# Dense jobs of a fused transformer layer issued in two parts over two slots, at new places

### Which function is being tuned?

```
x = x + attn(layernorm(x))      # 16 heads, each with two softmax maps of depth 8
    q, k = rope(x @ Wq.T), rope(x @ Wk.T); v = x @ Wv.T
    o = softmax(q1 k1 * s) @ v - lam * softmax(q2 k2 * s) @ v
    attn = rms_norm(o) * gamma * (1 - LAMBDA_INIT) @ Wo.T
x = x + ffn(layernorm(x))       # silu(x w1q) * (x w3q) @ w2q, weights in {-s, 0, s}
```

### Which lines change?

The jobs QK, V, OP, A, B and DN are issued in two parts: the first half of their products in the slot before their own, the second in it. Banks are no longer given out in turn but by a small plan that takes the bank that is free first. All dense jobs but OT and MT get new places, and with them the rope operations, casts and the second layer norm. The value products are issued as before. SyncE writes the parts of k a stage later, and GpSimd starts a layer norm of the same slot ahead of the output normalisation. In the round after the last batch both parts run in one slot.

```diff
-PV_SLOTS = (0, 2, 4, 6)
...
-X1T_AT = (7, 8)
-QK_AT = (9, 11, 13, 15)
-AT_AT = (18, 19)
-OP_AT = (21, 23)
-X2T_AT = (31, 33)
-A_AT = (35, 39, 43, 47, 53, 59)
-B_AT = (37, 41, 45, 51, 55, 61)
-DN_AT = (3, 4, 5, 6)
-V_AT = (29, 62)
+X1T_AT = (8, 9)
+QK_AT = (12, 14, 16, 18)
+AT_AT = (19, 20)
+OP_AT = (23, 25)
+X2T_AT = (31, 32)
+A_AT = (37, 41, 45, 49, 53, 57)
+B_AT = (39, 44, 47, 52, 55, 60)
+DN_AT = (1, 3, 5, 7)
+V_AT = (28, 30)
 LN1_AT = (1, 3, 4)
-LN2_AT = (23, 27, 28)
-ROPE_AT = {13: (0, 6), 18: (6, 11), 20: (11, 14), 24: (14, 16)}
-CAST_AT = {18: (0, 1), 24: (2, 3)}
+LN2_AT = (25, 28, 28)
+ROPE_AT = {16: (0, 6), 22: (6, 11), 30: (11, 14), 37: (14, 16)}
+CAST_AT = {21: (0, 1), 36: (2, 3)}
...
-ORDER = [job for t in sorted(JOBS) for job in JOBS[t]]
-BANK = {job[1:]: n % 2 for n, job in enumerate(ORDER)}
+IN_TWO = ("QK", "V", "OP", "A", "B", "DN")
+BUSY = {"AT": 2, "X2T": 2, "A": 2}
+
+
+def pieces_at(t, i):
+
+    if i >= B:
+        return [job + (part,) for job in jobs_at(t, i) for part in range(2)]
+    first = [job + (0,) for job in jobs_at(t + 1, i) if job[1] in IN_TWO]
+    return ([job + (0,) for job in jobs_at(t, i) if job[1] not in IN_TWO] + [job + (1,) for job in jobs_at(t, i)] + first)
+
+
+def _banks():
+
+    bank, free = {}, [0, 0]
+    for t in range(8 * QUADS):
+        for _, name, n, part in pieces_at(t, 0):
+            if part == 0:
+                end = t + (name in IN_TWO)
+                bank[name, n] = min(range(2), key=lambda x: free[x])
+                assert free[bank[name, n]] <= t, (name, n, t)
+                free[bank[name, n]] = end + BUSY.get(name, 1)
+    return bank
+
+
+BANK = _banks()
...
-                        if k == 3:
+                        if k == 4:
                             write_parts(1, i + 1)
-                        if k == 4:
                             for q in range(4):
                                 load_stack(i + 1, q)
...
-            def dense(name, n, b):
-                d = take_bank(name, n, b)
+            def dense(name, n, b, part=None):
+
+                if part != 1:
+                    taken[name, n] = take_bank(name, n, b)
+                d = taken[name, n]
+                halves = range(2) if part is None else (part,)
+                if name not in IN_TWO and part == 1:
+                    return
...
                 elif name == "QK":
-                    pe.wait_ge(pre_used, NPRE * b + QK_READY)
-                    for c in range(EC):
+                    if part != 1:
+                        pe.wait_ge(pre_used, NPRE * b + QK_READY)
+                    for c in halves:
...
-                    mm.then_inc(pre_ready, 1)
+                    if part != 0:
+                        mm.then_inc(pre_ready, 1)
...
-                    for cat, name, n in jobs_at(t, i):
+                    for cat, name, n, part in pieces_at(t, i):
                         if runs(cat, name, n, att, pre, post, down):
                             b, q = job_batch(cat, name, n, i)
-                            dense(name, q, b)
+                            dense(name, q, b, part)
...
-                    if t % 8 == 5 and (att if k >= 2 else post):
-                        out_normalise(*job_batch("att", "OT", k, i))
                     if pre and t == LN1_AT[2]:
                         layer_norm(0, x_pre, x1n, i + 1)
                     if pre and t in ROPE_AT:
                         rope_ops(i + 1, *ROPE_AT[t])
                     if post and t == LN2_AT[2]:
                         layer_norm(1, x2, x2n, i - 1)
+                    if t % 8 == 5 and (att if k >= 2 else post):
+                        out_normalise(*job_batch("att", "OT", k, i))
```

More of the change, by code:

```diff
@@ L110 @@
 LAST_JOBS = {}
-for _t, _jobs in JOBS.items():
+for _t, _jobs in sorted(JOBS.items()):
     for _cat, _name, _n in _jobs:
@@ L465, in _ @@
             last_on_bank = {}
+            taken = {}
             def take_bank(name, n, b):
@@ L537, in dense @@
                                            start=(c == 0 and (w, a) == PASSES[0]), stop=(c == EC - 1 and (w, a) == PASSES[-1]))
-                    mm.then_inc(pre_ready, 1)
+                    if part != 0:
+                        mm.then_inc(pre_ready, 1)
                 elif name == "V":
-                    for t in range(2 * n, 2 * n + 2):
+                    for t in (2 * n + h for h in halves):
                         for c in range(EC):
@@ L560, in dense @@
                 elif name == "OP":
-                    pe.wait_ge(post_used, NPOST * b + POST_USED["AT", 1] + 1)
-                    for t in range(2 * n, 2 * n + 2):
+                    if part != 1:
+                        pe.wait_ge(post_used, NPOST * b + POST_USED["AT", 1] + 1)
+                    for t in (2 * n + h for h in halves):
                         for c in range(EC):
@@ L567, in dense @@
                                                stop=(c == EC - 1 and (w, a) == PASSES[-1]))
-                    mm.then_inc(post_ready, 1)
+                    if part != 0:
+                        mm.then_inc(post_ready, 1)
                 elif name == "X2T":
@@ L572, in dense @@
                 elif name in "AB":
-                    pe.wait_ge(post_used, NPOST * b + POST_USED["X2T", 1] + 1)
-                    for c in range(EC):
-                        for part in range(2):
+                    if part != 1:
+                        pe.wait_ge(post_used, NPOST * b + POST_USED["X2T", 1] + 1)
+                    for c in halves:
+                        for a in range(2):
                             mm = pe.matmul(d[0:HB, :], t13[:, "AB".index(name), c, n * HB:n * HB + HB],
-                                           x2T[:, part, c, :], start=(c == 0 and part == 0),
-                                           stop=(c == EC - 1 and part == 1))
-                    mm.then_inc(post_ready, 1)
+                                           x2T[:, a, c, :], start=(c == 0 and a == 0),
+                                           stop=(c == EC - 1 and a == 1))
+                    if part != 0:
+                        mm.then_inc(post_ready, 1)
                 elif name == "DN":
-                    for m in range(NB):
+                    for m in (h * NB // 2 + j for h in halves for j in range(NB // 2)):
                         if n == 0:
                             pe.wait_ge(glo_done, NB * b + m + 1)
[L584 to L587, removed]
+                        for a in range(2):
+                            mm = pe.matmul(d[:, 0:E], gT[:, a, m, n * P:n * P + P], t2[:, m, :],
+                                           start=(m == 0 and a == 0), stop=(m == NB - 1 and a == 1))
+                    if part != 0:
+                        mm.then_inc(down_ready, 1)
             def iteration(i, att, pre, post, down):
@@ L597, in iteration @@
                         transposed_scores(i, k, m)
-                    if m in PV_SLOTS and (att if k else post):
-                        values(*((i, k - 1) if k else (i - 1, QUADS - 1)), PV_SLOTS.index(m))
-                    for cat, name, n in jobs_at(t, i):
+                    if m % 2 == 0 and (att if k else post):
+                        values(*((i, k - 1) if k else (i - 1, QUADS - 1)), m // 2)
+                    for cat, name, n, part in pieces_at(t, i):
                         if runs(cat, name, n, att, pre, post, down):
                             b, q = job_batch(cat, name, n, i)
-                            dense(name, q, b)
+                            dense(name, q, b, part)
             pe.wait_ge(ld_w["ident"], 16)
```

### What does the profiler show before the change?

The page is one execution under the profiler, slowest core; times in us unless marked ns, Lnnn a source line. Parts: engine busy times, 40 slices in busy tenths (PEclk is TensorE's granted clock), DMA queues, the critical chain, the costliest instruction groups (busy, mean ns, idle before and its releaser), DMA issues. The chain is left out here.

```text
span 1038.9 us, 18247 instructions
## 1 busy us (share of the span) xinstructions
PE 907.7 (87%) x6150; PEld 334.3 (32%) x6150; DVE 874.6 (84%) x1658; ACT 729.9 (70%) x1379; POOL 605.2 (58%) x1110
## 2 busy tenths in 40 slices
PE   4289988889998899989998899989999899989957
PEld 2112222233342333433342333433343333333334
DVE  4997788889988899889988999889987999899224
ACT  2116787778877788678877788678867888778703
POOL 1103854587556855586657854686657855355642
PEclk9656799999999999999999999999999999999978
DMA  5310121102020112002020112002020111000000
GB/s 185 119 44 2 40 75 42 32 32 73 22 62 23 62 52 73 21 32 72 22 83 22 43 52 73 22 32 73 22 82 32 37 48 52 22 3 2 21 21 21
DMA packets 41918, 47.93 MB, mean 46 GB/s; under 512 B 3894, under 2 KB 34402, under 8 KB 41826
## 3 DMA queue, kind: packets, MB, share of 16 engines
q1 hardware_dynamic: 41826, 46.76, 14.1%
HBM read 29.45 MB, written 17.30 MB: 45 GB/s over the span
## 5 line engine op out<-in xcount | busy, mean ns | idle before, releaser
L777 DVE TENSOR_REDUCE row_max<-s 128x1 f32<-128x512 f32 x1024 | 649.4, 682 | 59.3 <-PE s L507 56.2
L647 ACT ACTIVATE probs<-st 128x512 f32<-128x512 f32 x1024 | 556.3, 598 | 150.0 <-PE st L495 143.0
L507 PE MATMUL s<-k_stack,q_stack 32*128 32x512 f16 x1024 | 263.1, 400 | 46.0 <-DVE row_max L777 44.4
L495 PE MATMUL st<-q_stack,k_stack 32*128 32x512 f16 x1024 | 274.2, 394 | 6.7 <-ACT probs L647 0.4
L518 PE MATMUL o_bank<-probs,v_sb 128*17 128x512 f32 x2048 | 277.9, 616 | 0.7 <-ACT o_sb L670 0.7
L507 PEld LDWEIGHTS s<-k_stack,q_stack 32*128 32x128 f16 x1024 | 62.4, 91 | 321.3 <-DVE row_max L777 240.6
L1124 POOL TENSOR_TENSOR o_rms<-o_ms,minus_half 128x8 f32<-128x8 f32 x64 | 106.5, 1663 | 5.0
L1139 POOL TENSOR_TENSOR gT<-x1n,gT 114x512 f16<-114x512 f32 x48 | 55.6, 1158 | 74.4 <-ACT gT L710 74.4
L1105 POOL TENSOR_SCALAR o_mul<-o_scaled,neg_lam 128x128 f32<-128x128 f32 x64 | 39.1, 611 | 99.9 <-DVE o_scaled L803 99.8
L576 PE MATMUL d<-x2T,t 128*114 128x512 f16 x336 | 89.5, 389 | 6.3 <-DVE x2T L840 6.3
L495 PEld LDWEIGHTS st<-q_stack,k_stack 32*128 32x128 f16 x1024 | 70.4, 91 | 69.9 <-ACT probs L647 61.2
(11 more groups left out here) (133 smaller groups left out, 1037.6 us busy)
## 6 DMA issues: line engine op xcount, KB each, us to landing
q_stack<-stack_q SPq DMA_DIRECT2D x64, 128.0 KB, 2.2
k_stack<-stack_k SPq DMA_DIRECT2D x64, 128.0 KB, 2.3
x_pre<-in_x SPq DMA_DIRECT2D x8, 512.0 KB, 4.0
stack_q<-parts SPq DMA_DIRECT2D x8, 512.0 KB, 2.7
stack_k<-parts SPq DMA_DIRECT2D x8, 512.0 KB, 3.2
q_stack<-max_rows SPq DMA_DIRECT2D x256, 2.0 KB
x_res<-in_x SPq DMA_DIRECT2D x8, 512.0 KB, 3.9
out<-x SPq DMA_DIRECT2D x8, 512.0 KB, 2.9
```

Source lines behind the costliest of these rows:

```text
L495: pe.matmul(st_bank[j][:, :], k_stack[rows, q, chunk * P:chunk * P + P], q_stack[rows, q, :], start=True, stop=True).then_inc(st_ready, 1)
L507: pe.matmul(s_bank[S_BANKS[n]][:, :], q_stack[rows, q, tile * P:tile * P + P], k_stack[rows, q, :], start=True, stop=True).then_inc(s_read ...
L647: act.activation(probs[:, q % 2, chunk, 2 * pair + j, :], st_bank[j][:, :], ACT.Exp, scale=exp_unit).then_inc(exp_done, 1)
L777: dve.tensor_reduce(row_max[:, q % 2, m // 2, max_slot(m, j):max_slot(m, j) + 1], s_bank[S_BANKS[16 * q + 2 * m + j]][:, :], AX.X, ALU.max ...
```

### What were the times without the change?

| what | value |
|---|---|
| median of 3 runs | 1038.72 us (1037.06 to 1042.44) |
| the profiled execution: its time, its span | 1040.77 us, 1038.9 us |
| TensorE busy | 907.7 us (87%) |
| VectorE busy | 874.6 us (84%) |
| ScalarE busy | 729.9 us (70%) |
| GpSimd busy | 605.2 us (58%) |
| row maxima, VectorE | 1024 of 682 ns |
| exponentials, ScalarE | 1024 of 598 ns |

### Faster or slower?

Run time went up by 3.2%.

The changed kernel takes 1072.82 us (median; 1071.97 to 1076.74) against 1040.58 us for the kernel before in the same comparison: a ratio of 1.0321, 95% interval 1.0279 to 1.0363. It is slower by 32 us. The profiled execution took 1071.97 us with a span of 1070.1 us.

The account below looks back on a forecast made before the run. VectorE and TensorE were taken to share the limit, VectorE full at the gate jobs. Gains of 2.5, 1 and 2 us less 2.5 to 3 us: net 2.5 us a round, some 7 rounds, 18 us, so 1021 us (1001 to 1043).

Parts of the forecast that it names:

- a third of VectorE's wait for them: Row maxima on VectorE wait 6.0 us for scores; about a third was to go, gaining 2 us a round.
- the way to the other side: Halves of A, B, QK beside value products starve VectorE, 0.3 us per gate job, about 1057 us; chance of slower 0.23.
- 24 more switches between small and full tiles, and the halves beside value products: On TensorE, extra tile switches and halves in the value products' slots were to cost 2.5 to 3 us a round.
- The AT transpose's wait of 1.3 us and the slow stretch behind it: The second AT transpose's wait for the max rows' copy and slow value products after it were to go, about 2.5 us.
- Half of the closing sum's wait for DN: The closing sum waits 2.0 us for DN; half was to go, gaining 1 us a round.

### Why was the prediction wrong?

The forecast was 1021 us, faster; the kernel took 1072.8 us against 1040.6, slower by 3.2%. The main cause is dense work put into the slots of the value products: a half of every split job now stands beside them (in slots 44 and 52 halves of two jobs), most of these slots grow to about 2.4 us, VectorE runs out of score tiles, and the slots between cannot give it back below the 1.2 to 1.3 us that their own two reductions take on VectorE. With the gate jobs A and B alone put back, whole and in slots without value products, the kernel took 1049.0 us; with V put back so as well, 1039.6; with DN too, 1034.5.

- **Scores were to come sooner between halves, so that a third of VectorE's wait for them goes, 2 us a round.** This is the step that failed. It looked at the job that is cut, not at the slot that receives the other half. VectorE's wait for scores did not fall by a third but grew from 6.0 to 15.3 us over 130 us. The forecast had the mechanism, but only as the way to the other side, in a chance of 0.23 for slower: halves of A, B and QK starving VectorE, 0.3 us at each of 12 gate jobs, 25 us, some 1057 us in all (25 us on top of 1038.7 would be 1064). Putting A and B back gave 23.8 us, but that the sizes meet is partly luck: 14.5 of these came from the new places and not from the halves, and V and DN, which this way left out, gave 9.4 and 5.1 us more. The profile before already had the sign: in the gate stretch VectorE was busy 14.91 of 15 us with jobs and value products in alternate slots, and TensorE was busy 14.95 of 15, so there was no room for a longer slot.

- **24 more switches between small and full tiles, and the halves beside value products, were to cost 2.5 to 3 us a round.** The sum held nothing else against the change, and this was too small. By the steps of the runs, over some 7 rounds, A and B cost 3.4 us a round (23.8 / 7), V 1.3 (9.4 / 7) and DN 0.7 (5.1 / 7), together 5.5. Of A and B's part, 9.3 us went when they were issued whole at their new slots and 14.5 us when they were moved back. So the halves come near the forecast's price (A and B 1.3, DN 0.7 and, with its place, V 1.3 us a round), and what the sum put at nothing is the new places: whole B jobs beside value products cost as well.

- **How much of a half is a switch.** Timelines of a whole gate job in the kernel before, and of a half in the changed kernel, each with the next score matmul:

```profile
612.45 1.07 PE L576 MATMUL d<-x2T,t 128*114 128x512 f16 x4
613.45 0.39 PE L507 MATMUL s<-k_stack,q_stack 32*128 32x512 f16 x2
...
645.17 0.64 PE L611 MATMUL d<-x2T,t 128*114 128x512 f16 x2
645.74 0.39 PE L530 MATMUL s<-k_stack,q_stack 32*128 32x512 f16 x2
```

  The whole job of four products holds TensorE for 1.00 us, a half for 0.57 us, so two halves take 0.14 us more than the whole. As two pairs of halves stand together in slots 44 and 52, 12 jobs make at most 10 pieces more, 1.4 us a round, an estimate of 10 us in 7 rounds; the measured 9.3 us are in keeping with it. The Trainium skill, page "TensorEngine Tiling (Array Packing)", section "Key Properties", says that a change of tiling mode drains the engine; the 0.14 us is in keeping with that, though no run here counted drains by themselves. How the 9.3 us divide between drains and uneven slots was not tried apart.

- **The AT transpose's wait of 1.3 us and the slow stretch behind it were to go, 2.5 us a round.** Both went, and slots 16 to 23 fell by 1.5 us a round, but nearly all of it is the clock (1.00 in place of 0.90), and the wait by itself did not bring the clock down. With only V, DN and X1T moved in the kernel before, the transpose still waits, and the same slots take 15.25 us at a clock of 1.00, against 16.63 before and 15.13 as changed:

```profile
327.36:342.61 15.25, 13.45 (x107) 5.76 (x107) 13.79 (x25) 11.88 (x23) 13.62 (x12) 1.00 0.14 53
...
334.55 0.66 PE L524 MATMUL d<-ident,attn 128*128 128x128 f32 x4 [1.28 <-ACT max_rows L679]
```

  So the wait's going, together with the jobs that moved, is worth some 0.1 us, and the fall of the clock, some 1.4 us, moves with other edits too. The kernel with only QK and OP in two parts keeps the shorter slots 16 to 23; it ends 6 us ahead of the kernel before, not 18.

- **Half of the closing sum's wait for DN was to go, 1 us.** The wait did go, but slots 0 to 7 fell by only 0.4 us, with halves of DN in all eight of them. DN whole in slots without value products made the same eight slots 14.27 us, 1.4 us less than the halves did.

- **The halves are not bad everywhere.** With all jobs whole at the new places, where QK and V stand beside value products, the kernel took 1078.7 us, and its slots 8 to 31 took 50.5 us a round against 48.0 with halves. In these runs cutting helped a job that must stand in a slot already long, and harmed one that had a slot to itself: at the old places the halves made the kernel 1083.2 us. Whether QK and OP would be better whole in odd slots was not tried at the new places.

### What carries over to other kernels?

When one engine's in-order list is fed into another through a few banks, look at each slot's length, not at the average: a slot longer than the banks hold work for costs its excess, and a short neighbour gives nothing back below the consumer's own time. Before a job is cut in two, ask which slot receives the other half. When a change bundles cuts and places, put back one kind of job at a time; that found the loss and a version that beats both, by 0.5% against the kernel before. And read what an edit gives from slots at the same granted clock: the same edit was worth 0.9 us a round where the clock held and nothing over the whole run.

### What did the runs show of the hardware?

- Two value products took as long as four (1.04 and 1.05 us): the four, which write four groups of partitions, run beside each other. Cutting them two and two took twice the time for a chunk and made the kernel before 1129.5 us.
- Less work on TensorE made the kernel before slower: with half of each value product left out it took 1048.1 us against 1039.7. Its granted clock was 0.877 over the run against 0.943 (means over the two levels, 1.2 and 2.4 GHz), and rounds at a mean of 0.90 took 119.5 us where those at 0.94 took 116.1.
- A small shift of work moved the fall of the clock. In the kernel before, the clock was 0.90 in slots 16 to 23 and 1.00 elsewhere in the shown round. With V taken out of slot 62 and DN and X1T moved, it was 1.00 in slots 16 to 23 and 0.90 in slots 24 to 31 and, in most rounds, in slots 0 to 7. There TensorE was at the lower level for a part of a 5 us window (0.66), after slots 56 to 63 in which it idled 1.3 us of 13.5; a DN job took 2.23 us, against 1.47 at full clock. One such fall made slots 16 to 23 1.4 us longer (16.63 against 15.25 us, with the same jobs in them).
